# Four attention layers in one kernel: the order of two layers' first entries, one values product a place sooner, table loads at the residual sum

## The chip, the cores and the metric

One Trainium2 chip, 8 cores, one batch element on each; the cores do not talk to each other and every core runs the same program. The metric is device microseconds of the slowest core. PE is TensorE, PEld its weight loads, ACT is ScalarE, DVE is VectorE, POOL is GpSimd, SP is the queue that issues the weight transfers. TensorE's granted clock is given as a share of 2.4 GHz; its lower level, 1.2 GHz, shows as 0.50.

## The reference

x is 112 x 512 per batch element, the context ctx 375 x 512. Four layers follow each other, each of them attention and then an MLP (512 to 2048 to 512, gelu), with residual sums:

- L0: 16 heads of 32; queries from x, keys and values from ctx and x together; an integer mask on ctx's part; RMS norm ahead of the MLP.
- L1: two attentions with 16 heads of 128 each, queries from the layer norm of x, keys and values from ctx with one added bias row, then a layer norm and the MLP with the exact gelu.
- L2: layer norm, 16 heads of 32 over ctx with a boolean mask, layer norm, MLP.
- L3: as L0, with its own weights.

```
attn = softmax(where(mask, q @ k.T * scale, -inf));  x = x + (attn @ v) @ w_o + b_o
x = x + gelu(norm(x) @ w1 + b1) @ w2 + b2
```

Everything is float32. Products that need the precision are made of three products of a high and a low part (hi.hi + hi.lo + lo.hi).

## The kernel before

**One list orders all engines.** `make_plan` (L91) writes out a list of items, and each engine walks the same list and does its own part of every item. So a place in the list is a place in every engine's in-order queue. Engines meet by semaphores alone. `keys`, `values` and `out` are `mm3` products (L552, lines 554 to 556 on PE); `query` (L590) and `fc1` (L675) are plain ones. `split` makes the high part of a weight half on ScalarE (L742) and the low part on VectorE (L883). Weights come as units of 1 MB in two halves, on SP, in the order in which the list first names them; `place_units` (L275) gives each unit one of 12 slots for its raw form and its low part, and another for its high part, by counting places in the list. SP waits only for the last reader of a slot's former owner.

**Banks.** Keys and values share two banks in turn, scores two others. `scores` and `fc1` wait until the bank's user before last has been read: for L0, L2 and L3 by VectorE's masked reduction (L956), which adds the mask, writes the rows to `prob` and leaves the extremum.

**Attention with 32-wide heads (L0, L2, L3).** Four chunks of four heads are worked as eight pairs of heads, n = 0 to 7. For a pair: `scores` (PE L617, DVE L956), `exps` (ACT L801), `norm` (DVE L964, L968), `turn` (PE transposes at L629, ACT eviction), and for each chunk `pv` (PE L650), `attended` (ACT, DVE) and `out`. `enter_wide` (L117) puts the first three pairs' scores, `wide_attention` (L124) then walks n with pair n's turn, n+1's norm, n+3's scores and n+2's exponentials, and sets given fillers behind each n: products or splits for later use, so that engines have work between the dependent steps.

`other queries` is VectorE's split of the three later query chunks. `keys` in L3 also go through ScalarE (high part with bias, L743) and VectorE (low part, L884) before scores can read them.

**Between attention and MLP** stands `boundary` (L184): `add` (residual sum, DVE L991), `layernorm` (DVE, one power on POOL L540), `between` fillers, PE warm-up products on the identity (L561), `turn_h` (PE transposes of the normalised x at L671, evicted in quarters by ACT and DVE to hT), more warm-up, `behind` fillers, and `resid`, which prepares the next residual sum. Boundaries 0, 3, 5 and 7 lead to an MLP, 1, 2, 4 and 6 to an attention. Boundary 6 has no norm: x itself is turned, and hT also becomes part of the context (`x_split`).

**ScalarE's tables.** `load_table` (L736) is an activation on one column with no wait. Where the wanted function is in another table than the one at hand, a table load is set ahead of it. It is called at the start for the exponential, and in ScalarE's `turn_h` (L822): for the MLP's gelu, or for the exponential.

Of the kernel before, what the change touches and what calls it, by code (L numbers as in the profile page):

```python
# [24 lines left out]
ACT = mybir.ActivationFunctionType  # L25
# [21 lines left out]
class Layer:  # L47


    def __init__(self, name, kind, groups, scale):  # L50
# [14 lines left out]
MLPS = [("L0", ACT.Gelu_apprx_tanh), ("L1", ACT.Gelu), ("L2", ACT.Gelu_apprx_tanh), ("L3", ACT.Gelu_apprx_tanh)]  # L65

ADDS = ["L0.bo", "L0.b2", "L1a.bo", "L1b.bo", "L1.b2", "L2.bo", "L2.b2", "L3.bo", "L3.b2"]
NORMS = [("rms", "L0.pn", None, 1e-6), ("ln", "L1a.lns", "L1a.lno", 1e-5), ("ln", "L1b.lns", "L1b.lno", 1e-5),
         ("ln", "L1.lns", "L1.lno", 1e-5), ("ln", "L2.lns", "L2.lno", 1e-5), ("ln", "L2m.lns", "L2m.lno", 1e-5),
         ("turn", None, None, None), ("rms", "L3.pn", None, 1e-6)]  # L70
# [20 lines left out]
def make_plan():  # L91
# [13 lines left out]
    def put(*items):  # L105
        plan.extend(items)

    def both(unit):
        return [("split", unit, piece) for piece in (0, 1)]
# [4 lines left out]
    def pair(kind, g, n):  # L114
        return [(kind, g, n // 2, n % 2)] if 0 <= n < 2 * GC else []

    def enter_wide(g, *fillers):  # L117

        put(*pair("scores", g, 0), *pair("exps", g, 0), *fillers[0])
        put(*pair("scores", g, 1), *pair("exps", g, 1), *fillers[1])  # L120
        put(("other queries", g), *pair("norm", g, 0), *fillers[2])
        put(*pair("scores", g, 2), *fillers[3])

    def wide_attention(g, fillers, between=()):  # L124

        for n in range(2 * GC):
            c = n // 2
            put(*pair("turn", g, n), *pair("norm", g, n + 1), *pair("scores", g, n + 3), *pair("exps", g, n + 2), *fillers[n])
            if n % 2 == 1:
                if c > 0:  # L130
                    put(("out", g, c - 1))
                put(("pv", g, c), ("attended", g, c))
        put(*between, ("out", g, GC - 1))
# [35 lines left out]
    def mlp(m, behind):  # L169

        for u in range(MU):
            put(("load", ("w1", m, u)))
            if u > 0:
                split(("w2", m, u))
            put(("fc1", m, u))
            if u == 0:
                split(("w2", m, u))
            if u > 0:
                put(("fc2", m, u - 1))
        for u in behind:  # L180
            split(u)
        put(("fc2", m, MU - 1))

    def boundary(i, between=(), behind=()):  # L184

        put(("add", i), ("layernorm", i), *between, ("warm", "norm", i), ("turn_h", i), ("warm", "h", i), *behind, ("resid", i + 1))
# [31 lines left out]
    mlp(1, [("o", 9)])  # L218
    boundary(4, [("values", 9, 1)], [("query", 9)])
    v_10, o_10 = both(("v", 10)), both(("o", 10))  # L220
    enter_wide(9, [], [], [("values", 9, 2)], [])
    wide_attention(9, [[], [], [v_10[0]], [], [v_10[1]], [], [], []], [("values", 10, 0)])
    boundary(5, [("values", 10, 1)], [("values", 10, 2)])
    mlp(2, [("k", 10)])

    boundary(6, [], [("x_split", 1), ("query", 10), ("keys", 10, 0)])
    enter_wide(10, [("keys", 10, 1)], [], [("keys", 10, 2)], [])
    wide_attention(10, [[("values", 10, 3)], [o_10[0], ("keys", 10, 3)], [], [o_10[1]], [], [], [], []])
    boundary(7)
    mlp(3, [])  # L230
    put(("add", 8))
# [1 line left out]


PLAN = make_plan()

NTH, _seen = {}, {}
# [116 lines left out]
MLP_OF = {norm: m for m, norm in MLP_NORM.items()}  # L354
# [7 lines left out]
def program(nc, ctx_d, xt_d, x_d, w_d, vec_d, rows_d, value_rows_d, mask_int_d, mask_bool_d, out_d):  # L362
    with ExitStack() as st:
# [3 lines left out]
        def sem(name):  # L367
            return st.enter_context(nc.semaphore(name))
# [50 lines left out]
        w_split, k_split, q_hi, q_split, s_low, s_rden, s_prob, o_split, x_split = (  # L419
            sem(n) for n in ("weights_split", "keys_split", "query_hi", "query_split", "lowest", "reciprocals",  # L420
                             "probs", "attended_split", "x_split"))
# [56 lines left out]
        def half_bank(banks, c):  # L478

            return banks[c // 2][:, c % 2 * LQ:(c % 2 + 1) * LQ]  # L480
# [254 lines left out]
        def _(act):  # L735
            def load_table(function):  # L736

                act.activation(warm[:], zero[:], function)  # L738

            def hi_of(dst, src, bias=None, scale=1.0):  # L740
                if bias is None:
                    return act.activation(dst, src, ACT.Copy, scale=scale)  # L742
                return act.activation(dst, src, ACT.Identity, bias=bias, scale=scale)  # L743

            def split(item, unit, piece):
                act.wait_ge(*in_raw(unit, piece))
                half = part_of(unit, piece)
                if unit[0] == "ctx":
                    act.wait_ge(const, 5)
                    ks = slice(2 * piece, 2 * piece + 2)  # L750
                    hi_of(ctx[:, HI, ks, 0:LP], raw_of(unit)[:, 0:KC * LP].rearrange("p (k t) -> p k t", k=KC)[:, ks, :]).then_inc(w_hi, 1)
                    return
                if piece == 0 and HIGH[unit][1] is not None:
                    act.wait_ge(*slot_free(HIGH[unit][1]))
                hi_of(split_of(unit, HI)[:, half], raw_of(unit)[:, half]).then_inc(w_hi, 1)

            def x_split_hi(item, i):
                if i == 0:
                    act.wait_ge(xt_in, 16)
                else:  # L760
                    act.wait_ge(h_act, 14)
                    act.wait_ge(h_dve, 14)
                hi_of(ctx[:, HI, :, LP:LX], hT[:]).then_inc(x_hi, 1)

            def keys(item, g, c):
                L, slot = OF[g], CHUNK[g, c] % KRING
                act.wait_ge(k_mm, NTH[item] + 1)
                col = 4 * L.groups.index(g) + c
                w = LC if L.kind == "bias" else L.cols
                if L.kind == "bias":  # L770
                    at = COL[L.name + ".biask"] + col
                    hi_of(K[:, slot, HI, LC:LP], vec[:, at:at + 1])
                at = COL[L.name + ".bk"] + col
                hi_of(K[:, slot, HI, 0:w], KV_B[KV_USERS.index(item) % 2][:, 0:w], bias=vec[:, at:at + 1]).then_inc(k_hi, 1)
# [38 lines left out]
            def attended(item, g, c):  # L813

                L, a = OF[g], NTH[item] % 2
                at = COL[L.name + ".bv"] + 4 * L.groups.index(g) + c
                act.wait_ge(pv_mm, NTH[item] + 1)
                if NTH[item] > 1:
                    act.wait_ge(o_mm, NTH[item] - 1)
                hi_of(O[:, a, HI, :], PV_B[:, 0:LQ], bias=vec[:, at:at + 1]).then_inc(o_hi, 1)  # L820

            def turn_h(item, i):  # L822
                kind, scale, offset, _ = NORMS[i]
                if i in MLP_OF:
                    load_table(MLPS[MLP_OF[i]][1])
                else:
                    load_table(ACT.Exp)
                act.wait_ge(h_mm, 2 * i + 1)
                for k in (0, 1):
                    src = half_bank((PV_B, O_B), k)  # L830
                    if kind == "turn":
                        hi_of(hT[:, k, :], src).then_inc(h_act, 1)
                    else:
                        b = vec[:, COL[offset] + k:COL[offset] + k + 1] if offset else zero[:]
                        hi_of(hT[:, k, :], src, bias=b, scale=vec[:, COL[scale] + k:COL[scale] + k + 1]).then_inc(h_act, 1)
# [17 lines left out]
            for item in PLAN:  # L853
                if item[0] == "split":
                    split(item, *item[1:])
                elif item[0] == "x_split":
                    x_split_hi(item, *item[1:])
                elif item[0] == "keys":
                    if first:
                        act.wait_ge(vec_in, 16)  # L860
                        first = False
                    keys(item, *item[1:])
                elif item[0] == "values":
                    values(item, *item[1:])
                elif item[0] == "query":
                    query(item, *item[1:])
                elif item[0] == "exps":
                    exps(item, *item[1:])
                elif item[0] == "turn":
                    turn(item, *item[1:])  # L870
                elif item[0] == "attended":
                    attended(item, *item[1:])
                elif item[0] == "turn_h":
                    turn_h(item, *item[1:])
                elif item[0] == "fc1":
                    fc1(item, *item[1:])
# [283 lines left out]
```

## Time and profile before

| | us |
|---|---|
| runs shown: median of 3 (lowest, highest) | 548.19 (530.47, 549.85) |
| the profiled execution | 531.6 |
| its span, slowest core (3) | 529.6 |
| spans of the other cores | 527.0 to 528.1 |
| PE busy, core 3 | 499.7 (94%) |
| PEld busy | 429.5 (81%) |
| DVE busy | 310.3 (59%) |
| ACT busy | 293.9 (56%) |
| POOL busy | 17.2 (3%) |

The page's line of PE's granted clock, in 40 slices of 13.2 us, shows 9 (90% or more) everywhere but in the first two slices and in the 35th, 36th and two after 500 us. L2's attention lies from about 379 to 411, its MLP up to 444, L3's attention from 446 to 495. Timelines below give start and length of an instruction or of a run of like ones; "[1.56 <-issue]" behind a row is idle time of that engine just ahead of it and what ended it, "issue" being nothing that the profile shows. A busy PE is not PE at its peak: products are pipelined and may wait inside a run.

### The profile page before, as it was taken

The page shows a single profiled execution, that of the slowest core. Times are in us where ns is not written, and L with a number is a line of the kernel's source. Part 1 is how long each engine was busy: PE and PEld are TensorE (multiplying, and loading weights), DVE is VectorE, ACT ScalarE, POOL GpSimd, SP SyncE. Part 2 cuts the span into 40 slices and gives each one's busy share as a digit, 9 for nine tenths or more (in the row PEclk, how much of TensorE's full clock was granted, in tenths as well). Part 3 has the DMA queues.
Part 4 walks back from the last instruction along what each step waited for, and adds up shares of the span by engine and source line. Part 5 has one row for each costly group of instructions (what it writes and reads, how often), then busy time and mean ns, then how long its engine had stood idle before and what let it go on. Part 6 is the DMA issues. An engine that isn't in the chain of part 4 may idle for free.

```text
span 529.6 us, 9084 instructions; the slowest of 8 cores (527.0 to 529.6 us)
## 1 busy us (share of the span) xinstructions
PE 499.7 (94%) x3360; PEld 429.5 (81%) x3360; DVE 310.3 (59%) x684; ACT 293.9 (56%) x640; POOL 17.2 (3%) x38
## 2 busy tenths in 40 slices
PE   3999999999989999999999999999998998899897
PEld 3767788889879899889989899888766887666795
DVE  3386734665565756755565657556575375458372
ACT  3357835554555656735565656464486464348371
POOL 2000000010000000010000000000000100000000
PEclk8899999999999999999999999999999999879999
DMA  8997247990610908481371809489970199710000
GB/s 204 284 295 245 83 160 252 267 283 29 192 48 18 280 22 243 122 240 52 89 229 39 267 15 269 161 242 266 302 226 2 51 252 296 231 50 32 2 1 19
DMA packets 24394, 84.21 MB, mean 159 GB/s; under 512 B 3040, under 2 KB 3824, under 8 KB 24352
## 3 DMA queue, kind: packets, MB, share of 16 engines
q1 hardware_dynamic: 22848, 80.70, 50.7%
q0 software_dynamic: 1216, 2.55, 2.4%
q8 instruction: 29, 0.48, 0.4%
q10 hardware_dynamic: 288, 0.37, 0.3%
q14 instruction: 13, 0.11, 0.1%
HBM read 83.37 MB, written 0.23 MB: 158 GB/s over the span
## 4 chain that ended last, share of the span: by engine, by line
PE 68%; issue 17%; ACT 6%; DVE 5%; DMA 3%; SPq 1%; POOL 0%; POOLq 0%
PE bank L554 14%; PE bank L556 13%; PE bank L555 13%; PE bank L683 8%; PE bank L601 6%; PE bank L617 5%; PE bank L629 3%; PE bank L642 3%; DMA raw<-weights 3%; DVE wsp L883 3%; ACT wsp L742 2%; ACT prob L801 1%; PE bank L650 1%; ACT L738 1%; SPq L506 1%
## 5 line engine op out<-in xcount | busy, mean ns | idle before, releaser
L883 DVE TENSOR_TENSOR wsp<-raw,wsp 128x1024 fp32r<-128x1024 f32 (+1 forms) x100 | 118.1, 1202 | 40.4 <-ACT wsp L742 40.2
L742 ACT ACTIVATE wsp<-raw 128x1024 fp32r<-128x1024 f32 (+1 forms) x100 | 101.2, 1040 | 15.2 <-PE bank L556 12.7
L554 PE MATMUL bank<-ctx,wsp 128*128 128x376 f32 (+1 forms) x176 | 65.1, 370 | 6.4 <-DVE wsp L883 6.4
L556 PE MATMUL bank<-ctx,wsp 128*128 128x376 f32 (+1 forms) x176 | 61.3, 348 | 0.0
L555 PE MATMUL bank<-ctx,wsp 128*128 128x376 f32 (+1 forms) x176 | 61.3, 348 | 0.0
L683 PEld LDWEIGHTS bank<-hT,raw 128*128 128x128 f32 x512 | 58.8, 192 | 2.5 <-issue 1.6
L683 PE MATMUL bank<-hT,raw 128*128 128x112 f32 x512 | 59.1, 275 | 1.2 <-ACT hT L743 1.2
L554 PE MATMUL bank<-wsp,ctx 128*128 128x512 f32 (+3 forms) x140 | 58.5, 418 | 0.8 <-DVE wsp L883 0.8
L556 PE MATMUL bank<-wsp,ctx 128*128 128x512 f32 (+3 forms) x140 | 56.2, 401 | 0.0
L555 PE MATMUL bank<-wsp,ctx 128*128 128x512 f32 (+3 forms) x140 | 56.0, 400 | 0.0
L742 ACT ACTIVATE V<-bank 128x512 f32<-128x512 f32 (+3 forms) x35 | 20.9, 598 | 59.8 <-PE bank L556 59.8
L617 PE MATMUL bank<-K,Q 32*112 32x488 f32 (+2 forms) x240 | 46.8, 380 | 4.0 <-issue 2.4
L601 PE MATMUL bank<-hT,raw 128*128 128x112 f32 x352 | 41.4, 275 | 1.5 <-DMA raw<-weights 1.1
L554 PEld LDWEIGHTS bank<-ctx,wsp 128*128 128x128 f32 x176 | 33.7, 191 | 10.5 <-issue 9.3
L601 PEld LDWEIGHTS bank<-hT,raw 128*128 128x128 f32 x352 | 40.3, 192 | 2.1 <-DMA raw<-weights 1.3
L629 PE MATMUL bank<-ident,prob 112*128 112x112 f32 (+3 forms) x272 | 36.6, 264 | 3.7 <-DVE prob L968 2.8
L617 PEld LDWEIGHTS bank<-K,Q 32*112 32x112 f32 (+1 forms) x240 | 27.9, 173 | 14.0 <-issue 6.1
L629 PEld LDWEIGHTS bank<-ident,prob 112*128 112x128 f32 (+3 forms) x272 | 29.8, 143 | 10.1 <-issue 5.5
L884 DVE SCALAR_TENSOR_TENSOR K<-bank,vec,K 128x375 fp32r<-128x375 f32 (+2 forms) x44 | 27.5, 624 | 15.5 <-ACT K L743 15.5
L801 ACT ACTIVATE prob<-prob,low 112x488 f32<-112x488 f32 (+1 forms) x48 | 31.8, 671 | 6.9 <-DVE low L956 6.9
L556 PEld LDWEIGHTS bank<-ctx,wsp 128*128 128x128 f32 x176 | 33.8, 192 | 1.2
L555 PEld LDWEIGHTS bank<-ctx,wsp 128*128 128x128 f32 x176 | 33.9, 193 | 0.9
(96 smaller groups left out, 753.9 us busy)
## 6 DMA issues: line engine op xcount, KB each, us to landing
raw<-weights SPq DMA_DIRECT2D x150, 512.0 KB, 7.7
brow<-bias_rows POOLq DMA_DIRECT2D x9, 224.0 KB, 7.6
raw<-weights SPq DMA_DIRECT2D x4, 256.0 KB, 10.7
raw<-ctx_t SPq DMA_DIRECT2D x2, 375.0 KB, 6.0
hT<-x_t ACTq DMA_DIRECT2D x1, 224.0 KB, 3.3
x<-x_rows POOLq DMA_DIRECT2D x1, 224.0 KB, 10.5
out<-x SPq DMA_DIRECT2D x1, 224.0 KB, 2.4
mask_i<-mask_int POOLq DMA_DIRECT2D x1, 164.1 KB, 10.6
```

The lines of the kernel that those rows point to most:

```text
L554: pe.matmul(out, lhs(HI), rhs(HI), start=start, stop=False)
L555: pe.matmul(out, lhs(HI), rhs(LO), start=False, stop=False)
L556: return pe.matmul(out, lhs(LO), rhs(HI), start=False, stop=stop)
L601: last = pe.matmul(half_bank((T_B, Q_B), c), w[:, k, c * P:(c + 1) * P], hT[:, k, :], start=k == H_ORDER[0], stop=k == H_ORDER[-1])
L617: last = pe.matmul(S_B[S_USERS.index(user) % 2][0:LQ, 0:L.cols], Q[r, a, c * LQ:(c + 1) * LQ], K[r, slot, b, 0:L.cols], start=(a, b) == (H ...
L629: last = pe.transpose((T_B, Q_B)[n][0:m, t * LQ:(t + 1) * LQ], prob[0:LQ, score_row(g, SCORE[g, c] + j), t0:t0 + m], ident[0:LQ, 0:LQ])
L642: last = pe.matmul(PV_B[:, 0:LQ], V[0:m, g % 2, t, c * P:(c + 1) * P], PT[0:m, CHUNK[g, c] % 2, t * LQ:(t + 1) * LQ], start=t == 0, stop=t ...
L683: last = pe.matmul(b[:, c * LQ:(c + 1) * LQ], w[:, k, c * P:(c + 1) * P], hT[:, k, :], start=k == H_ORDER[0], stop=k == H_ORDER[-1])
L742: return act.activation(dst, src, ACT.Copy, scale=scale)
L801: act.activation(row, src, ACT.Exp, bias=low[0:LQ, n % 8:n % 8 + 1], scale=-1.0, accum_out=den[0:LQ, n % 8:n % 8 + 1]).then_inc(s_exp, 1)
L883: return dve.tensor_tensor(dst, src, hi.bitcast(F32), ALU.subtract)
L884: return dve.scalar_tensor_tensor(dst, src, bias, hi.bitcast(F32), ALU.add, ALU.subtract)
```

## The change

1. `enter_wide` goes. L2 and L3 get entries written out at their places. In L2 the second pair's scores move behind `other queries`, `values 9 2` and the first norm, and stand directly ahead of the third pair's. In L3 keys 1 moves ahead of the first scores, keys 2 ahead of the first norm, and `values 10 3` ahead of the third pair's scores.
2. L3's values products 10 0 to 10 2, done during L2, move one place ahead: 10 0 from behind the last `pv` to n = 5, 10 1 from boundary 5's `between` to behind the last `pv`, 10 2 from its `behind` to its `between`. The halves of v 10's split move from n = 2 and 4 to n = 0 and 2, those of o 10 from n = 1 and 3 to n = 0 and 2.
3. ScalarE calls `load_table` at `add` instead of in `turn_h`.

```diff
-    enter_wide(9, [], [], [("values", 9, 2)], [])
-    wide_attention(9, [[], [], [v_10[0]], [], [v_10[1]], [], [], []], [("values", 10, 0)])
-    boundary(5, [("values", 10, 1)], [("values", 10, 2)])
+    put(*pair("scores", 9, 0), *pair("exps", 9, 0), ("other queries", 9), ("values", 9, 2), *pair("norm", 9, 0))
+    put(*pair("scores", 9, 1), *pair("exps", 9, 1), *pair("scores", 9, 2))
+    wide_attention(9, [[v_10[0]], [], [v_10[1]], [], [], [("values", 10, 0)], [], []], [("values", 10, 1)])
+    boundary(5, [("values", 10, 2)])
     mlp(2, [("k", 10)])
 
-    boundary(6, [], [("x_split", 1), ("query", 10), ("keys", 10, 0)])
-    enter_wide(10, [("keys", 10, 1)], [], [("keys", 10, 2)], [])
-    wide_attention(10, [[("values", 10, 3)], [o_10[0], ("keys", 10, 3)], [], [o_10[1]], [], [], [], []])
+    boundary(6, [], [("x_split", 1), ("query", 10), ("keys", 10, 0), ("keys", 10, 1)])
+    put(*pair("scores", 10, 0), *pair("exps", 10, 0), ("other queries", 10), ("keys", 10, 2), *pair("norm", 10, 0))
+    put(*pair("scores", 10, 1), *pair("exps", 10, 1), ("values", 10, 3), *pair("scores", 10, 2))
+    wide_attention(10, [[o_10[0]], [("keys", 10, 3)], [o_10[1]], [], [], [], [], []])
...
             def turn_h(item, i):
                 kind, scale, offset, _ = NORMS[i]
-                if i in MLP_OF:
-                    load_table(MLPS[MLP_OF[i]][1])
-                else:
-                    load_table(ACT.Exp)
                 act.wait_ge(h_mm, 2 * i + 1)
...
+                elif item[0] == "add" and item[1] < len(NORMS):
+
+                    load_table(MLPS[MLP_OF[item[1]]][1] if item[1] in MLP_OF else ACT.Exp)
```

## Rows read from the trace of the kernel before

**Rows 1.** Cores view: core, span from first to last instruction, mean granted clock.

```profile
core 6: 527.9 us, clock 0.987
```

**Rows 2.** Waits view, core 3, whole span: us in total, times, longest.

```profile
ACT wsp L742 <- DMA raw<-weights: 2.4, 2, 1.9
...
PE bank L683 <- ACT hT L743: 1.2, 2, 0.7
```

**Rows 3.** Timeline, core 3, PE, L2: start, us, line, form, [idle before <-releaser].

```profile
378.78 3.80 PE L601 MATMUL bank<-hT,raw 128*128 128x112 f32 x32 [0.34 <-ACT hT L743]
...
388.78 0.81 PE L629 MATMUL bank<-ident,prob 112*128 112x112 f32 x6
...
393.16 0.81 PE L629 MATMUL bank<-ident,prob 112*128 112x112 f32 x6
...
398.56 0.81 PE L629 MATMUL bank<-ident,prob 112*128 112x112 f32 x6 [0.34 <-DVE prob L968]
...
403.92 0.81 PE L629 MATMUL bank<-ident,prob 112*128 112x112 f32 x6 [0.36 <-DVE prob L968]
...
418.14 1.04 PE L683 MATMUL bank<-hT,raw 128*128 128x112 f32 x8
```

**Rows 4.** Timeline, core 3, all engines, boundary 3, same columns.

```profile
345.61 1.28 ACT L738 ACT_TABLE_LOAD   x1
...
346.17 0.85 PE L561 MATMUL bank<-ident 128*128 128x128 f32 x6
...
347.02 0.76 ACT L743 ACTIVATE hT<-bank,vec 128x112 f32<-128x112 f32 x2
...
347.59 7.37 PE L683 MATMUL bank<-hT,raw 128*128 128x112 f32 x64 [0.57 <-ACT hT L743]
```

**Rows 5.** Timeline, core 3, all engines, boundary 6 and entry of L3.

```profile
445.35 0.57 PE L671 MATMUL bank<-ident,x 112*128 112x112 f32 x4 [1.51 <-DVE x L991]
...
453.58 0.73 DVE L884 SCALAR_TENSOR_TENSOR K<-bank,vec,K 128x488 fp32r<-128x488 f32 x1 [4.25 <-ACT K L743]
...
454.41 0.92 PE L617 MATMUL bank<-K,Q 32*112 32x488 f32 x6 [1.56 <-issue]
...
455.33 0.67 DVE L956 CUSTOM_DVE_ANT_0 prob<-bank,mask_i 112x488 f32<-112x488 f32 x1 [0.42 <-PE bank L617]
...
457.33 0.18 ACT L801 ACTIVATION_READ_ACCUMULATOR prob<-prob,low 112x1 f32 x1
...
459.55 1.01 PE L617 MATMUL bank<-K,Q 32*112 32x488 f32 x6
...
464.30 0.96 PE L629 MATMUL bank<-ident,prob 112*128 112x112 f32 x8
...
465.90 1.92 PE L617 MATMUL bank<-K,Q 32*112 32x488 f32 x6 [0.64 <-DVE low L956]
...
478.68 0.98 PE L629 MATMUL bank<-ident,prob 112*128 112x112 f32 x8
```

**Rows 6.** Windows, cores 3, 0, 1, 6: stretch, engines' busy (count), granted clock, DMA.

```profile
454.40:478.70 24.30, 23.55 (x127) 16.24 (x127) 13.35 (x40) 11.16 (x25) 0.00 (x0) 0.79 0.39 121
...
462.00:468.00 6.00, 5.31 (x20) 3.46 (x21) 5.15 (x16) 2.36 (x6) 0.00 (x0) 0.67 0.00 0
...
456.00:462.00 6.00, 6.00 (x23) 4.45 (x23) 2.12 (x6) 2.15 (x5) 0.00 (x0) 0.72 0.92 272
...
453.00:460.00 7.00, 5.43 (x21) 3.99 (x20) 2.59 (x6) 2.15 (x5) 0.00 (x0) 0.80 0.97 351
```

**Rows 7.** Timeline, PE, core 0, then core 1: boundary 6's transposes, L3's third turn.

```profile
444.49 0.58 PE L671 MATMUL bank<-ident,x 112*128 112x112 f32 x4 [1.51 <-DVE x L991]
...
476.32 0.99 PE L629 MATMUL bank<-ident,prob 112*128 112x112 f32 x8
...
445.83 0.57 PE L671 MATMUL bank<-ident,x 112*128 112x112 f32 x4 [1.51 <-DVE x L991]
...
476.23 0.99 PE L629 MATMUL bank<-ident,prob 112*128 112x112 f32 x8
```

More of the change, by code:

```diff
@@ L115, in pair @@
         return [(kind, g, n // 2, n % 2)] if 0 <= n < 2 * GC else []
[L117 to L122, printed above, removed]
     def wide_attention(g, fillers, between=()):
```

## The prediction, made before the change was run

> **What bounds the kernel now.** I read the page, then the cores, then the waits, then timelines of the stretches that the change touches. The page shows TensorE (PE) busy for 94% of the span, no other engine above 59%, and a chain of waits made of PE's products; so the path is PE's own order, and a change pays only where PE stands idle, waits inside a group, or runs at the lower clock. The base is the page's span, 529.6 us on core 3; the cores view has core 6 next but one, at 527.9 [rows 1]. The profiled execution took 531.6, so 2.0 lie around the span; that is 0.2% above the lowest of the runs shown (530.47) and 3% under their median (548.19). My sum is for executions like the profiled one.
>
> The waits view shows three places where PE waits for ScalarE's hT: twice before fc1, 1.2 in all, once before a query, 0.34 [rows 2, 3]. Boundary 3 shows why [rows 4]: the table load starts at 345.61, after the eviction of `values`, and takes 1.28; hT starts at 347.02, fc1 at 347.59 after 0.57 idle.
>
> L3's entry shows the rest. PE stands 1.56 idle before the first scores, since K's first chunk must pass ScalarE and VectorE [rows 5]; and the mean granted clock is 0.79 from 454.4 to 478.7 [rows 6], against full speed in L2 by the page's clock line: for a part of it PE is at 1.2 GHz, ahead of and behind it at 2.4. From the transposes of x to the third `turn` core 3 took 33.33 (445.35 to 478.68), core 0 31.83 and core 1 30.40 [rows 5, 7]. Core 1's clock fell once, early, in 456 to 462, where its second keys lie; core 0's once, later, from 462 on, where values 10 3 lie [rows 6]; core 3's both times. So the early fall cost 33.33 - 31.83 = 1.50, the late one 33.33 - 30.40 = 2.93, and without a fall this stretch would take 28.9.
>
> **The change, part by part.** *Tables.* Eight loads and nine dummy activations are there before and after; only their place moves, ahead of the `between` evictions. In boundaries 0, 3 and 4 the load then runs under the values' products. Next late is the warm-up: in boundary 3 it lasts to 347.02 (346.17 + 0.85), where hT's parts are ready too, so fc1 gains 347.59 - 347.02 = 0.57. With 1.2 for the two fc1 and 0.34 for the query [rows 2, 3] this is 1.5. Boundaries 6 and 7 have no `between`, 2 has no load, in 1 and 5 no wait of PE for hT is in the list: nothing. Bounds 0.8 (if half is taken up by the next wait) and 1.6. If the cover (the values group) were gone, the 1.28 would be back.
>
> The Trainium skill's page "ScalarE: Activation LUTs", section "What ACT_TABLE_LOAD costs", charges a switch of tables with some 2.66, a drain of 1.38 behind the load. By it each of three boundaries would give 1.38 more, an estimate of 5.6 for this part. The trace does not agree: hT starts 0.13 after the load's end, the dummy between them, so I keep 1.5.
>
> *L2's entry.* Values 9 2 goes ahead of the second scores and covers their wait for the two score banks, but the second and third scores are now back to back and inherit it. From query to first turn stays 10.0 [rows 3]: 0, bounds -0.6 and +0.6, by the 0.64 that such a wait takes in L3 [rows 5]. *L2's fillers.* The halves of v 10's split go from pairs two and three to one and two. A pair of turns took 4.38 without a split (388.78 to 393.16), 5.40 with one and with an `out`, 5.36 with both and one scores fewer [rows 3]. An `out` is three products, a quarter of a values group (2.8, below), 0.7; scores are 0.7, from L3's 0.92 for 488 columns where L2 has 376. So the split cost 0.3 in the second pair, where scores fill PE, and 1.0 in the third. The first pair now loses 0.3 to 1.0, the third gains 1.0, and values 10 0, which comes to lie in it, covers its waits. Values 10 2 moves from behind the turn of h to ahead of it, where 10 1 was; hT's eviction before fc1 loses that cover, 0.3 by the query's 0.34. Sum +0.4, bounds -1.0 and +1.3; I take the low cost of the first pair, since its scores are those of the second.
>
> *L3's entry.* Keys 1 goes directly behind keys 0 and fills the 1.56. A keys group is 5.14 (454.41 to 459.55) less 0.92 of scores less 1.50 of fall, 2.7. PE's order then reads: keys 0 to 452.85, keys 1 to 455.6, scores 0 to 456.5, keys 2 to 459.2, scores 1 to 460.1, values 10 3 (2.8: 512 columns for 488) to 462.9. VectorE has now K1's low part ahead of the first reduction: K0's came 1.46 behind the products (453.58 + 0.73 - 452.85), so K1's ends at 457.0, and the residual sum still lies between; the reduction starts at least 1.7 later than its 455.33. Who waits for that: the exponentials (2.18 from reduction to end, 455.33 to 457.51), ScalarE's and VectorE's parts of K2 behind them, norm 0, the reductions of scores 1, and then scores 2, which gets its bank near 463. So turn 0 comes at 464 to 464.6, against 464.30 less 1.50 without the fall: 1.2 to 1.8 later, but with 2.8 of values done. That is +1.0 to +1.6. Behind it PE waited 0.64 before scores 3 [rows 5], of which part may go, while o_10's first half, now ahead of turn 1's eviction, may cost 0.3 to 1.0 as above. Sum +1.6, bounds 0.2 and 2.3.
>
> *Queues.* SP's list and its order stay: the units are first named in the same order, and working the placing rule through I find the same slots. Two transfers, w2 2 3 and w2 3 3, wait for the last read of v 9 and v 10, which come sooner. POOL's items keep their places. v 10 is split ten places sooner; ScalarE's only waits for weights are 2.4 in the first 60 us [rows 2], so it should be there: 0.
>
> *The clock.* Without falls core 3 stands at 529.6 - 4.43 = 525.2, core 6, which fell about once (0.80 of 7 us is 1.4 lost [rows 6]; I take 1.5), at 526.4, and that sets the end. Work gained is 1.5 + 0.4 + 1.6 = 3.5: 526.4 + 2.0 - 3.5 = **524.9** if no core falls. The early fall came behind the 1.56 idle, which goes. The late one came behind turn 0 with its 0.64, which is rebuilt rather than removed; no product group lies there now, so a fall costs less than 2.93. I put 0.6 for it on the core that ends last: **525.5**.
>
> **Rivals.** *Denser than worked out* (20%): no fall, and the waits between L3's first turns go too. 524.9 less the 1.64 at scores 3 (0.64 before it, 1.92 for 0.92 inside it) and less L2's upper bound in place of its sum, 0.9: 522.3, from 519.5 to 524. For it: L2, with the same pairs, has the full clock. Against it: part of the 1.92 is the fall's, which the sum already has.
>
> *The clock falls as before* (15%): the slowest core keeps both falls, and only the work is gained: 531.6 - 3.5 = 528.1. For it: on core 0 the fall came behind waits of 0.64 alone, with the 1.56 long past. Against it: the early fall loses what stood ahead of it. The Trainium skill's page "TensorE: Matmul & The Clock Gate", section "A second HAM failure mode: psum-queue depth-cycling", says that short idles between groups of products are enough to make the clock swing. Core 0's trace agrees, L2's stretch does not.
>
> *Slower* (10%): the softmax chain takes the place of the filler. Place: L3's first four turns, which lost values 10 3. It decides if the first reduction comes so late that scores 2 and turn 1 both wait for VectorE and every core then runs two long falls there. Price: 2 x 2.93 for the falls, 1.0 for v 10's first split at the dear end, L3's gain 0. From core 6's 526.4 + 2.0: less 1.5 for tables, plus 1.0, plus 5.9 = 533.8. For it: turn 0 does come later. Against it: L2's bare pairs run at full clock.
>
> That the change doesn't do what it says hardly can be: the load is an activation without a wait, at its place in the list.
>
> **How the numbers follow.** The forecast, tables and L3's entry with at most a part of a fall, has 55%, from 524 to 527.5. With 20%, 15% and 10% for the others, the range 521 to 529.5 holds the first and third cases and some six tenths of the second, 8 in 10; it leaves out the slower case and the best of the denser. Two per cent of 531.6 is 10.6, about what a measurement of this kernel can tell from no change: below 521.0 lies half of the denser case, 10%; above 542 only a worse form of the slower case, 2%; 88% within.
>
> **What would show it.** Right: the waits for hT, 1.2 and 0.34, gone and each load ahead of a values eviction; scores 0 of L3 without 1.56 idle; turn 0 to turn 2 of L3 shorter by some 3; L2 from query to fc1 near its 39.4 (378.78 to 418.14). Wrong: a load still behind an eviction, idle of PE before L3's scores 2 well above 0.7, a fall in L2, or ScalarE waiting for v 10.

## The result

The changed kernel took 527.93 us (median of 14 runs, 526.20 to 547.05), the kernel before 533.73 on the same chip (14 runs). The ratio is 0.9933, 95% interval [0.9912, 0.9955]: about 3.6 us faster, where 6 were forecast. A part of the executions is disturbed on one die whatever the kernel; the ratios here leave those out. The profiled execution took 530.5.

Three lines of the page after, its head first:

```profile
span 528.5 us, 9084 instructions; the slowest of 8 cores (521.9 to 528.5 us)
PE 504.5 (95%) x3360; PEld 434.7 (82%) x3360; DVE 310.4 (59%) x684; ACT 294.9 (56%) x640; POOL 17.2 (3%) x38
PEclk9799999999999999999999999999965999989999
```

The clock line has a new dip: slices 30 and 31, "65", are L2's attention, at full clock before. (The line of before dips in slices 1, 2, 35 and 36 alone, and not behind 500 us.) PE is busy for 4.8 us more than before although it does the same work in a shorter span: it is busy more slowly.

**The tables do what was forecast.** Boundary 3 on core 3, ScalarE and then TensorE (start, us, line, form, [idle before <-releaser]), as [rows 4] before:

```profile
340.53 1.28 ACT L733 ACT_TABLE_LOAD   x1
...
343.44 0.60 ACT L737 ACTIVATE V<-bank 128x512 f32<-128x512 f32 x1 [1.41 <-PE bank L551]
344.62 0.78 ACT L738 ACTIVATE hT<-bank,vec 128x112 f32<-128x112 f32 x2 [0.58 <-PE bank L666]
...
344.61 0.85 PE L556 MATMUL bank<-ident 128*128 128x128 f32 x6
345.29 2.94 PE L678 MATMUL bank<-hT,raw 128*128 128x112 f32 x25
```

The load now stands ahead of the eviction of `values`, and fc1 follows the warm-up with no idle. From boundary 0's turn of h to L2's query core 3 took 294.25 (81.64 to 375.89), before 296.46 (82.32 to 378.78): 2.2 gained.

**L3 does better than forecast.** TensorE on core 3, against [rows 5]:

```profile
444.43 0.57 PE L666 MATMUL bank<-ident,x 112*128 112x112 f32 x4 [1.51 <-DVE x L985]
...
454.49 0.93 PE L612 MATMUL bank<-K,Q 32*112 32x488 f32 x6
...
462.00 1.14 PE L612 MATMUL bank<-K,Q 32*112 32x488 f32 x6
463.08 0.99 PE L624 MATMUL bank<-ident,prob 112*128 112x112 f32 x8
463.99 1.21 PE L612 MATMUL bank<-K,Q 32*112 32x488 f32 x6
...
471.04 0.99 PE L624 MATMUL bank<-ident,prob 112*128 112x112 f32 x8
```

The idle spells of 1.56 and 0.64 are gone and so is the fall: x's transposes to third turn take 26.61 (444.43 to 471.04), before 33.33. Six cores show 26.6; cores 4 and 7 fell once, behind turn 1, and took 28.2.

**L2 loses.** TensorE on core 3, then on core 7, which was the slowest, and windows of core 7 (stretch, its length, then busy time and count of PE, PEld, DVE, ACT, POOL, the granted clock, DMA's share and GB/s):

```profile
375.89 3.72 PE L596 MATMUL bank<-hT,raw 128*128 128x112 f32 x32
...
383.23 0.77 PE L612 MATMUL bank<-K,Q 32*112 32x376 f32 x6
384.74 1.13 PE L612 MATMUL bank<-K,Q 32*112 32x376 f32 x6 [0.74 <-DVE low L950]
385.80 0.81 PE L624 MATMUL bank<-ident,prob 112*128 112x112 f32 x6
...
390.04 0.79 PE L645 MATMUL bank<-turned,V 128*32 128x112 f32 x24 [0.67 <-issue]
391.19 0.81 PE L624 MATMUL bank<-ident,prob 112*128 112x112 f32 x6 [0.36 <-DVE prob L962]
391.98 1.63 PE L612 MATMUL bank<-K,Q 32*112 32x376 f32 x6
393.55 1.41 PE L624 MATMUL bank<-ident,prob 112*128 112x112 f32 x6
```

```profile
385.98 1.13 PE L612 MATMUL bank<-K,Q 32*112 32x376 f32 x6 [0.73 <-DVE low L950]
387.04 1.34 PE L624 MATMUL bank<-ident,prob 112*128 112x112 f32 x6
...
403.82 1.41 PE L624 MATMUL bank<-ident,prob 112*128 112x112 f32 x6
...
410.53 0.81 PE L624 MATMUL bank<-ident,prob 112*128 112x112 f32 x6
```

```profile
376.00:383.00 7.00, 6.97 (x55) 6.29 (x56) 3.15 (x12) 2.78 (x9) 0.09 (x1) 1.00 1.02 320
383.00:390.00 7.00, 6.27 (x34) 4.24 (x33) 4.94 (x20) 4.42 (x14) 0.00 (x0) 0.80 0.95 307
390.00:397.00 7.00, 7.00 (x53) 5.36 (x52) 5.68 (x20) 5.86 (x16) 0.00 (x0) 0.50 0.33 126
397.00:404.00 7.00, 7.00 (x48) 4.55 (x48) 4.22 (x15) 4.30 (x13) 0.00 (x0) 0.50 0.00 0
404.00:411.00 7.00, 7.00 (x50) 5.53 (x50) 1.76 (x7) 3.35 (x10) 0.00 (x0) 0.74 0.01 2
```

The six transposes of a `turn` take 0.81 at 2.4 GHz and 1.41 at 1.2. That is how a fall is read from a timeline; the windows show the same as 0.50. All eight cores fell in L2 in this execution, some for 7 us (core 3), some for 20. Falls differ from one execution to the next: in three of the others core 1 stands at a mean clock of 0.992 and a span of 519.3 to 520.9, so it hardly fell. Where cores are counted here and below, it is in the one profiled execution of each kernel. From query to fc1 L2 took 39.34 to 39.37 on every core before; after, 41.33 on core 3 (375.89 to 417.22), 42.4 on cores 0 and 2, and 45.12 to 45.18 on the other five.

The slowest cores of the two profiled runs, part by part (core 3 before, core 7 after): up to L2's query 378.78 and 377.15; L2 39.36 and 45.15; the MLP 27.21 and 27.21; L3 from x's transposes to the end of the span 84.25 and 78.99. So -1.6 + 5.8 + 0 - 5.3 = -1.1, the two spans' difference. L2 gave back what L3 brought.

### The profile page after: what moved, and what is told of

It is laid out like the page before. It is cut to its first block, busy times and chain, and to the rows that moved or that the text cites. A ratio compares the mean times of both kernels' runs of the same rounds, so it can differ in the third digit from the quotient of the medians.

```text
span 528.5 us, 9084 instructions; the slowest of 8 cores (521.9 to 528.5 us)
## 1 busy us (share of the span) xinstructions
PE 504.5 (95%) x3360; PEld 434.7 (82%) x3360; DVE 310.4 (59%) x684; ACT 294.9 (56%) x640; POOL 17.2 (3%) x38
## 4 chain that ended last, share of the span: by engine, by line
PE 72%; issue 15%; DVE 6%; ACT 3%; DMA 2%; POOL 1%; SPq 0%; ACTq 0%; POOLq 0%
PE bank L549 14%; PE bank L551 14%; PE bank L550 13%; PE bank L678 8%; PE bank L596 6%; PE bank L612 5%; PE bank L624 4%; DVE wsp L877 3%; PE bank L637 3%; DMA raw<-weights 2%; ACT wsp L737 2%; PE bank L645 1%; PE bank L556 1%; PE bank L666 1%; DVE x L985 0%
## 5 line engine op out<-in xcount | busy, mean ns | idle before, releaser
L612 PE MATMUL bank<-K,Q 32*112 32x488 f32 (+2 forms) x240 | 48.1, 399 | 1.8 <-issue 0.8
L624 PE MATMUL bank<-ident,prob 112*128 112x112 f32 (+3 forms) x272 | 40.0, 281 | 2.5 <-DVE prob L962 1.7
L624 PEld LDWEIGHTS bank<-ident,prob 112*128 112x128 f32 (+3 forms) x272 | 32.2, 154 | 9.6 <-issue 6.2
L612 PEld LDWEIGHTS bank<-K,Q 32*112 32x112 f32 (+1 forms) x240 | 28.9, 186 | 11.4 <-issue 5.0
L796 ACT ACTIVATE prob<-prob,low 112x488 f32<-112x488 f32 (+1 forms) x48 | 31.8, 669 | 7.6 <-DVE low L950 7.6
```

Source lines behind the costliest of these rows:

```text
L612: last = pe.matmul(S_B[S_USERS.index(user) % 2][0:LQ, 0:L.cols], Q[r, a, c * LQ:(c + 1) * LQ], K[r, slot, b, 0:L.cols], start=(a, b) == (H ...
L624: last = pe.transpose((T_B, Q_B)[n][0:m, t * LQ:(t + 1) * LQ], prob[0:LQ, score_row(g, SCORE[g, c] + j), t0:t0 + m], ident[0:LQ, 0:LQ])
L796: act.activation(row, src, ACT.Exp, bias=low[0:LQ, n % 8:n % 8 + 1], scale=-1.0, accum_out=den[0:LQ, n % 8:n % 8 + 1]).then_inc(s_exp, 1)
```

## The experiments

Three theories went in. *Clock*: L2's new order sets TensorE to 1.2 GHz, and that is its price. *Wait*: L2's order costs by new waits (the 0.67 ahead of `pv 0`, the 0.36 ahead of turn 2), the fall being only a sign. *Moved fall*: the clock falls once on each core, in L2 or in L3.

**e1_tables: the tables alone.** The kernel before, with `load_table` at `add`.

> The kernel before with ScalarE's table loads moved to the residual sum, and nothing else. Clock theory (L2's new order is where TensorE falls to 1.2 GHz, and this gives back what the tables and L3 bring): no more than the tables' own share, 1.5 us (ratio about 0.997), no fall in L2, L3's falls as in the kernel before, and TensorE's wait for hT at the third boundary gone. Wait theory (L2's order costs by its waits, the fall being only its sign): the same 1.5 us. Moved-fall theory (the clock falls once on each core, in L2 or in L3): the same 1.5 us, with the falls in L3.

Measured 530.56, ratio 0.9991 [0.9970, 1.0012]. The gain of 2.2 is in the trace (boundary 0's turn of h to L2's query 294.29 on core 3), and every theory missed what followed: five cores fell shortly at 379 to 388, at L2's entry, a sixth at 400 to 409, and each lost 1.5 there (query to fc1 40.8 against 39.3 on cores 4 and 7). Core 3:

```profile
379.10 0.77 PE L617 MATMUL bank<-K,Q 32*112 32x376 f32 x6
380.60 1.13 PE L617 MATMUL bank<-K,Q 32*112 32x376 f32 x6 [0.74 <-DVE low L955]
```

Between scores 0 and 1 TensorE stands idle for 0.74, and the windows show the fall from 382 on. The kernel before has the same idle and no fall. What differs is what stood ahead: there hT came 0.34 late. In L3 the old order did not fall on every core either: core 4 went through it in 28.82 with no fall.

**e2_l3: L3's entry alone.**

```diff
-    boundary(6, [], [("x_split", 1), ("query", 10), ("keys", 10, 0)])
-    enter_wide(10, [("keys", 10, 1)], [], [("keys", 10, 2)], [])
-    wide_attention(10, [[("values", 10, 3)], [o_10[0], ("keys", 10, 3)], [], [o_10[1]], [], [], [], []])
+    boundary(6, [], [("x_split", 1), ("query", 10), ("keys", 10, 0), ("keys", 10, 1)])
...
```

> The kernel before with L3's new entry and values, and nothing else. Clock theory: faster by 2.3 us of TensorE's stretch from x's transposes to the third turn, and by 1 to 3 more as falls in L3 go: 3 to 5 us (ratio 0.991 to 0.994), with no fall in L2. Wait theory: 2 to 3 us (0.994 to 0.996). Moved-fall theory: with no fall in L2, every core falls in L3 as before, and the gain is at most 2.3 us (0.996 or more).

Measured 526.21, ratio 0.9905 [0.9878, 0.9932], 5 us. From 376 to 482 no core fell; the stretch took 26.6 on all eight. By itself L3's part gives as much as the whole change or more, and the moved fall is refuted: in these stretches there is a kernel with none.

**e3_l2: L2's part alone.**

```diff
-    enter_wide(9, [], [], [("values", 9, 2)], [])
-    wide_attention(9, [[], [], [v_10[0]], [], [v_10[1]], [], [], []], [("values", 10, 0)])
-    boundary(5, [("values", 10, 1)], [("values", 10, 2)])
+    put(*pair("scores", 9, 0), *pair("exps", 9, 0), ("other queries", 9), ("values", 9, 2), *pair("norm", 9, 0))
...
```

> The kernel before with L2's new entry and places of its values and v 10, and nothing else. Clock theory: slower by 2 to 4 us (ratio 1.004 to 1.008), with a granted clock under 0.7 somewhere between L2's scores 2 and its values 10 on most cores, and L3's falls unchanged. Wait theory: slower by 0.7 to 1.3 us (1.001 to 1.003), the sum of the two new idle spells of 0.67 and 0.36 us ahead of pv 0 and turn 2, fall or no fall. Moved-fall theory: within 1 us either way, with a fall in L2 and none in L3.

Measured 535.79, ratio 1.0099 [1.0062, 1.0136]: 5 us slower, more than any theory had. All cores fell in L2, which took 42.3 to 45.3. Waits of 0.7 to 1.3 can't make that. The clock theory, with 2 to 4, is nearest, and it also missed that L3's falls did not stay. Seven cores went through L3's old order without one, as the moved-fall theory had it, though its time, within 1 us of before, is far off. The idle spells of L3 are the same:

```profile
449.69 0.57 PE L672 MATMUL bank<-ident,x 112*128 112x112 f32 x4 [1.51 <-DVE x L992]
...
458.73 0.92 PE L618 MATMUL bank<-K,Q 32*112 32x488 f32 x6 [1.57 <-issue]
...
468.78 1.41 PE L618 MATMUL bank<-K,Q 32*112 32x488 f32 x6 [0.64 <-DVE low L957]
...
478.45 0.79 PE L630 MATMUL bank<-ident,prob 112*128 112x112 f32 x6
```

This is core 3, 28.76 from transposes to third turn, and it gives the price of L3's old order without a fall: 28.8 (28.76 to 28.82 on the seven), against 26.6 for the new one.

**e4_tables_l3: the change without L2's part.** L2's three lines as in the `-` lines above.

> The changed kernel with L2's three lines as they were before. Clock theory: 6 us faster than the kernel before (5 to 7.5; ratio 0.986 to 0.991) and so 2 to 4 us faster than the changed kernel; no fall in L2 on any core, and falls in L3 on two cores at most. Wait theory: 4.3 to 5 us (0.991 to 0.992), about 1 us faster than the changed kernel. Moved-fall theory: 1.5 to 3.8 us (0.993 to 0.997), no faster than the changed kernel, with falls in L3 on all cores.

Measured 524.83, ratio 0.9876 [0.9848, 0.9904], clear of the changed kernel's interval. L3 26.6 everywhere, no long fall in L2; but the short fall of e1_tables again on six cores (L2 40.8 in place of 39.27), where the clock theory had none.

**e5_entry and e6_fillers: which half of L2's part.** e5 has L2's new entry and the old places of v 10 and values 10, e6 the reverse.

```diff
 (e5, against the changed kernel)
-    wide_attention(9, [[v_10[0]], [], [v_10[1]], [], [], [("values", 10, 0)], [], []], [("values", 10, 1)])
-    boundary(5, [("values", 10, 2)])
+    wide_attention(9, [[], [], [v_10[0]], [], [v_10[1]], [], [], []], [("values", 10, 0)])
+    boundary(5, [("values", 10, 1)], [("values", 10, 2)])
 (e6, against the changed kernel)
-    put(*pair("scores", 9, 0), *pair("exps", 9, 0), ("other queries", 9), ("values", 9, 2), *pair("norm", 9, 0))
-    put(*pair("scores", 9, 1), *pair("exps", 9, 1), *pair("scores", 9, 2))
+    enter_wide(9, [], [], [("values", 9, 2)], [])
```

> The changed kernel with only L2's entry in its new order (values 2 ahead of scores 1); L2's values 10 and the splits of v 10 stand where they stood before. Entry theory (values 2 moved ahead of scores 1 leaves no product group between scores 1 and the first out, and that stretch is what sets TensorE to 1.2 GHz): a fall in L2 as in the changed kernel, time as the changed kernel or slower (ratio 0.992 to 0.996). Filler theory (values 10 0 moved to a later turn and v 10's early splits make the fall): no long fall in L2, time as with L2 as before (0.986 to 0.989).

> The changed kernel with only L2's later pieces in their new places (v 10's splits at turns 0 and 2, values 10 0 after turn 5); L2's entry as before. Entry theory: no long fall in L2, a short one at most, ratio 0.986 to 0.990. Filler theory: the long fall stays, ratio 0.992 to 0.996, as the changed kernel.

Measured 528.08, ratio 0.9947 [0.9931, 0.9962], and 529.35, ratio 0.9972 [0.9946, 0.9999]. The entry theory and the filler theory were each right of their own half and wrong in excluding the other: either half brings a fall among the turns, on six cores of e5 and seven of e6 (four of these seven fell shortly at L2's entry too, as in e4). Core 3 of e5, then of e6:

```profile
385.02 1.14 PE L619 MATMUL bank<-K,Q 32*112 32x376 f32 x6 [0.74 <-DVE low L957]
386.09 0.81 PE L631 MATMUL bank<-ident,prob 112*128 112x112 f32 x6
386.83 1.56 PE L619 MATMUL bank<-K,Q 32*112 32x376 f32 x6
388.32 1.41 PE L631 MATMUL bank<-ident,prob 112*128 112x112 f32 x6
```

```profile
389.53 1.10 PE L618 MATMUL bank<-K,Q 32*112 32x376 f32 x6
391.15 1.06 PE L651 MATMUL bank<-turned,V 128*32 128x112 f32 x24 [0.52 <-issue]
392.29 1.38 PE L630 MATMUL bank<-ident,prob 112*128 112x112 f32 x6
```

In e5 the 0.74 of idle now stands at scores 2, with nothing but scores and turns behind it, where before `values 9 2` followed. In e6 the new spell is ahead of `pv 0`: v 10's first split stands ahead of turn 1's eviction on ScalarE (on core 3 of the changed kernel it takes 1.05 from 388.21, and the eviction starts only at 389.16). In both the first slow row follows. The cores that did not fall give the orders' own price at full clock: 39.10 on e5's cores 0 and 4, 39.43 on e6's core 2, 39.27 in e4_tables_l3. So the entry gains 0.2 and the fillers cost 0.2.

**e7_keep: the changed kernel with TensorE kept busy.** Products of the identity that nobody reads, set into L2's gaps.

```diff
-    put(*pair("scores", 9, 1), *pair("exps", 9, 1), *pair("scores", 9, 2))
-    wide_attention(9, [[v_10[0]], [], [v_10[1]], [], ...
+    put(*pair("scores", 9, 1), *pair("exps", 9, 1), ("keep", 0), *pair("scores", 9, 2), ("keep", 1))
+    wide_attention(9, [[v_10[0], ("keep", 2)], [("keep", 3)], [v_10[1], ("keep", 4)], [], ...
```

> The changed kernel with twelve 128 x 128 products of the identity, whose result nobody reads, set between L2's scores 1, scores 2 and first turns (3, 2, 2, 3 and 2 of them, 0.13 us each at 2.4 GHz, 1.6 us together, about 1.1 of them inside idle spells of 0.74 and 0.67 us). Clock theory: L2's fall gets shorter or goes, and the kernel is 1.5 to 4 us faster than the changed one (ratio 0.985 to 0.990). Wait theory: the waits stay and the products add up to 0.5 us, so no faster than the changed kernel (0.993 to 0.995).

Measured 524.57, ratio 0.9879 [0.9861, 0.9896]: 3 us faster than the changed kernel, by doing more work. A product shows as two records and takes 0.28, twice what I had put down, so the twelve make 3.3 and not 1.6; most of that lies in what was idle. Core 7:

```profile
383.00:390.00 7.00, 7.00 (x55) 5.28 (x54) 4.67 (x18) 5.05 (x14) 0.00 (x0) 1.00 0.96 341
390.00:397.00 7.00, 6.63 (x85) 4.86 (x83) 6.57 (x20) 6.60 (x20) 0.00 (x0) 1.00 0.11 40
397.00:404.00 7.00, 6.90 (x69) 5.07 (x57) 3.96 (x16) 4.80 (x14) 0.00 (x0) 1.00 0.01 2
```

No core fell, and L2 takes 39.9 on all eight, against 41.3 to 45.2 without them and 39.1 to 39.4 for L2's orders at full clock. The dependences and the order of real work are those of the changed kernel, so it is the clock that costs, and the wait theory falls. What brings the clock down is shown less sharply: the products fill idle spells and set 128 x 128 work into a stretch of small products, both at once, and no run does only one of the two.

**e8_keep_e4 and e9_keep_all: L2's old order with such products.** e8 has five between scores 0 and 1, e9 two more behind each of the first two turns.

> The changed kernel with L2's three lines as before, and five 128 x 128 products of the identity, whose result nobody reads, in the 0.74 us for which TensorE stands idle between L2's scores 0 and scores 1. Clock theory: the short falls at about 382 us, which six of eight cores showed without these products, go, and with them 0.5 to 2 us: ratio 0.984 to 0.987. If the short falls come from what lies ahead of scores 0, they stay and the ratio is 0.987 to 0.989.

> The changed kernel with L2's three lines as before and nine identity products that nobody reads: five between L2's scores 0 and 1, two behind turn 0's scores and two behind turn 1's. Clock theory: no fall in L2 on any core, and a time at or a little under that of the kernel with the five alone (ratio 0.983 to 0.987). If the one fall that was left there had another cause than the sparse first turns, it stays on some core and the ratio is 0.987 to 0.989.

Measured 524.18, ratio 0.9875 [0.9856, 0.9895], and 525.23, ratio 0.9889 [0.9864, 0.9914]. The short falls are gone; e8 kept one long fall, on core 6 from 390, which was its slowest (524.3), e9 none. The fall in e8 came with no idle time of TensorE in the rows ahead of it; every window of core 6 from 380 to 394 shows it fully busy:

```profile
388.71 0.81 PE L631 MATMUL bank<-ident,prob 112*128 112x112 f32 x6
389.45 1.12 PE L619 MATMUL bank<-K,Q 32*112 32x376 f32 x6
390.50 1.25 PE L652 MATMUL bank<-turned,V 128*32 128x112 f32 x24
391.68 1.41 PE L631 MATMUL bank<-ident,prob 112*128 112x112 f32 x6
```

So a visible idle spell is not needed for a fall, and by e2_l3, where eight cores kept the clock with the 0.74, it is not enough. Neither kernel is measurably faster than e4_tables_l3: L2 without a fall takes 39.4 in e8 and 40.2 in e9, against 39.27, so e9's products cost 0.9, more than half of the short fall, and its ratio misses the 0.983 to 0.987 of the clock theory.

**e10_keep_before: L3's old order, kept busy.** The kernel before with eleven identity products ahead of L3's scores 0 and five behind turn 0.

> The kernel before with identity products that nobody reads in L3's two idle spells: eleven ahead of scores 0 (1.56 us of idle) and five behind turn 0 (0.64 us of idle), and no other change. It prices L3's order without the clock. Clock theory: no fall in L3, 28.9 to 29.5 us from x's transposes to the third turn on every core in place of 30.3 to 33.3, and a kernel 1.5 to 3 us faster (ratio 0.994 to 0.997). Order theory (L3's gain came from its order and hardly from the clock): the stretch stays at 30.3 or more and the time within 1 us of the kernel before.

Measured 529.40, ratio 0.9954 [0.9935, 0.9974]. No core fell in L3; the stretch took 29.6 on each, 0.8 of it the products' own by e3_l2's 28.8. So of L3's gain 2.2 (28.8 to 26.6) is order, and the rest the falls that went: 1.5 on cores 1, 2, 5 and 6 before, 3.0 on 0, 4 and 7, 4.5 on core 3. L2 and its tables are here those of the kernel before, and yet core 3 fell shortly at L2's entry (40.92), with hT late by 0.35 as before.

**e12_real and e13_real_early: real work in the gaps.** Tables and L3 as changed; in L2 `values 9 2` between scores 0 and 1 and `values 10 0` between scores 1 and 2. For that v 10 must be split sooner: e12 does it at the end of the MLP ahead of L2, ahead of its last fc2, e13 in the pass of its third unit. L2's lines are shown against the kernel before.

```diff
-    mlp(1, [("o", 9)])
+    mlp(1, [("o", 9), ("v", 10)])        (e12)
+    mlp(1, [("o", 9)], ("v", 10))        (e13: split in the third unit's pass, behind fc2 of the second)
...
+    put(*pair("scores", 9, 0), *pair("exps", 9, 0), ("other queries", 9), ("values", 9, 2), *pair("norm", 9, 0))
+    put(*pair("scores", 9, 1), *pair("exps", 9, 1), ("values", 10, 0), *pair("scores", 9, 2))
+    wide_attention(9, [[], [], [], [], [], [], [], []], [("values", 10, 1)])
+    boundary(5, [("values", 10, 2)])
```

> The changed kernel with v 10 split during the MLP ahead of L2 and values 10 0 set between L2's scores 1 and scores 2, behind values 9 2 which stays ahead of scores 1: real products in both places, no identity products. Clock theory: no fall in L2, or one on a core or two, L2 from query to fc1 in 38.3 to 39.2 us, ratio 0.983 to 0.987. Wait theory: the earlier split of v 10 delays the MLP's weights or L2's entry, and with or without a fall L2 and the MLP ahead of it together take no less than in the changed kernel: 0.991 or more.

Only two of its runs can be compared, 524.43 and 525.25, so there is no ratio. L2 itself took 36.95 on the cores without a fall, 2.3 under e4_tables_l3's 39.27; but the split's 2.36 on VectorE stood ahead of the layer norm, and three cores fell behind that wait (a fourth, core 6, fell in L3). Core 0:

```profile
378.15 1.01 PE L666 MATMUL bank<-ident,prob 112*128 112x112 f32 x4 [2.38 <-DVE prob L1005]
```

> The changed kernel with values 10 0 between L2's scores 1 and scores 2 as in the run before, but v 10 split after the MLP's third unit in place of behind its last, where VectorE's 2.36 us for it stood ahead of the layer norm and left TensorE 2.37 us idle at the boundary. Clock theory: that idle and the falls at 376 to 382 us go, the query of L2 starts at 375 to 378, L2 takes 37.0 us without a fall, and the kernel is faster than all others here: ratio 0.977 to 0.983. Wait theory: the split has no room in the MLP either (VectorE idles 2.9 us around it, ScalarE's share and the weights come on top), TensorE waits there by 1 to 2.4 us and the ratio is 0.984 to 0.988.

Measured 521.55, ratio 0.9814 [0.9780, 0.9847]: the fastest, 10 us under the kernel before, its interval clear of the changed kernel's. The wait at the boundary is gone, no core fell from 340 to 482, and L2 takes 36.94 to 36.98 on all eight. Core 7:

```profile
376.37 3.72 PE L598 MATMUL bank<-hT,raw 128*128 128x112 f32 x32
380.02 0.77 PE L614 MATMUL bank<-K,Q 32*112 32x376 f32 x6
383.71 0.77 PE L614 MATMUL bank<-K,Q 32*112 32x376 f32 x6
387.38 0.77 PE L614 MATMUL bank<-K,Q 32*112 32x376 f32 x6
388.09 0.81 PE L626 MATMUL bank<-ident,prob 112*128 112x112 f32 x6
...
413.33 2.94 PE L680 MATMUL bank<-hT,raw 128*128 128x112 f32 x25
```

The three scores stand 3.7 apart, each pair of them with a values group between, and no idle ahead of any.

## Why the prediction was wrong

527.93 lies inside the range, but by luck: the gain was to be 6.1 (531.6 to 525.5) and was 3.6, larger gains in the tables and in L3 less a loss in L2 that the forecast did not have. The terms, those of work at full clock:

| step | forecast | measured | from |
|---|---|---|---|
| *Tables* | +1.5 (0.8 to 1.6) | +2.2 | turn of h at boundary 0 to L2's query |
| *L2's entry* | 0 (-0.6 to +0.6) | +0.2 | e5, unfallen cores |
| *L2's fillers* | +0.4 (-1.0 to +1.3) | -0.2 | e6, unfallen core |
| *L3's entry* | +1.6 (0.2 to 2.3) | +2.2 | 28.8 to 26.6 |
| *The clock*, L3 | +1.5 on core 6, less 0.6 for a fall left | +1.5 on core 6; a fall of 1.5 left on cores 4 and 7 | L3 26.6 and 28.2 after |
| *The clock*, L2 | 0 | -2.0 to -5.8 | L2 41.33 to 45.18 against 39.36 |

**The step that failed** is *The clock*; the text had named the sign, "a fall in L2". It looked for falls where they had been, in L3, and put a fall in L2 at nothing, since "L2's bare pairs run at full clock". In place of nothing it cost 2.0 to 5.8, on every core. The reason held for one trace: e1_tables shows the same order falling. In the order before, the spell at L2's entry is ahead of scores 1, and `values 9 2` comes directly behind those scores:

```profile
384.01 1.14 PE L617 MATMUL bank<-K,Q 32*112 32x376 f32 x6 [0.74 <-DVE low L956]
```

The change moved that group to the other side of the second scores and left the spell, 0.74 before and after, to scores and turns. *L2's entry* saw it exactly ("inherit it"), priced the wait right at 0, and did not carry it to the clock. The same holds for *L2's fillers*: the 0.3 to 1.0 for the split ahead of turn 1's eviction came (0.67 ahead of `pv 0`), and with it a second occasion to fall. Without L2's fall the measured terms give 526.4 + 2.0 - (2.2 + 0.2 - 0.2 + 2.2) = 524.0, and e7_keep, which has no fall and 0.6 more of L2 by its products (39.9 against 39.27), stands at 524.57.

**Tables** was right in mechanism and 0.7 short, outside its bounds. I let the warm-up run to the end of its row (346.17 + 0.85), but the next product starts 0.17 before that end (344.61 to 345.29 after is 0.68), so each of three places gains 0.17 more than the idle shown: 1.58 + 0.51 = 2.1. The Trainium skill's page "ScalarE: Activation LUTs", section "What ACT_TABLE_LOAD costs", gives a drain of 1.38 behind each load, by which the estimate was 5.6; the measured 2.2 speaks for the row.

**L3's entry** was right in order and in place. On core 3's clock of before turn 0 was to come at 464 to 464.6; it came 18.65 behind x's transposes, at 464.0. Scores 2 were to get their bank near 463: 462.9. The stretch without a fall was put at 28.9; seven cores of e3_l2 show 28.8. The sum was undersized, at 1.6 where 2.2 came and the bound was 2.3, since the 0.64 ahead of scores 3 went entirely.

**The rivals.** *Denser than worked out* is half right of L3: the 0.64 went, but the stretch came to 26.6, the main forecast's upper bound, and two cores kept a fall. L2 refuted the rest. *The clock falls as before* is near in time (528.1), but the falls are new ones in another layer. *Slower* had the mechanism that decided, bare scores and turns in a long fall on every core, in the wrong layer; e3_l2 shows that alone it would have made the kernel slower. Against it stood L2, which the change was just rearranging. The Trainium skill's page "TensorE: Matmul & The Clock Gate", section "A second HAM failure mode: psum-queue depth-cycling", says of another kernel that short and frequent idles between groups of products made the clock swing. I held L2's trace of before against it; L2's trace after agrees with it in that all eight cores fell behind spells of 0.74 or 0.67, while e8's core 6 fell with no such spell ahead.

**What stays open.** That L2's fall is what the change lost is shown; what sets a fall off is not. The spell of 0.74 at L2's entry stood in the kernel before and in e2_l3 with no fall on any core, in e10 with a fall on one, in e1_tables with one on five and in e4_tables_l3 on six, with the same order there. That filling the spell removes these short falls is shown by e8. Earlier hT goes with more of them, but e10's core 3 fell without it. Nor was it settled why L3's old order, falling on all eight cores before, fell on one only behind L2's long fall (e3_l2), or why core 6 fell in e8. Whether idle or the want of large products weighs more was not tested: products that fill a spell without being large, or large ones where there is no spell, would part the two.

## What to carry to other kernels

When a change moves a group of large products, look on both sides: the stretch that loses it is now bare, and what counts there is what the clock does, not how long TensorE waits (0.74 of idle, and a fall of 2 to 6 us). A clock line without a dip says that this execution held it, not that the stretch is safe in another order or with something else moved ahead of it. Split a change into its parts before judging it: one part of this one was worth 5 us faster and another 5 us slower, and the cure was to put a real group into each gap and to have its operands ready before the last step ahead of the boundary.

## What the runs showed of the hardware

- At 1.2 GHz TensorE reads as fully busy (7.00 of 7.00 from 390 to 397 on core 7) with no idle to show. The first large group does not end a fall at once: on core 7 the `out` at 399 still took 0.63 a product, against 0.39 at 2.4 GHz, and the clock came back inside `values 10 0`, where a product took 0.61 at 407.19 and 0.39 at 408.09.
- The price of a fall often repeats across cores and kernels: 1.5 (28.8 to 30.35 in L3, 39.27 to 40.8 in L2), 3.0 (28.8 to 31.8, 39.36 to 42.4) and 5.8 in L2. Others lie between, as the 2.0 of core 3 in the changed kernel.
- A product that follows a run of like ones starts 0.17 before the run's modelled end; an idle spell behind such a row hides 0.17 more than it shows.
